# Hidden tiles of the routed experts copied out by ScalarE and gated by GpSimd, and a first half batch in two units

**Profiler page.** How to read it: one execution, slowest core, us unless ns; L and a number is a source line. 1 busy time by engine, 2 the same in 40 slices (tenths; PEclk the granted TensorE clock), 3 DMA queues, 4 the chain that set the end, 5 groups by cost and what they waited for, 6 DMA issues and landing times. The chain is left out here.

```text
span 718.7 us, 13390 instructions
## 1 busy us (share of the span) xinstructions
PE 640.3 (89%) x4598; PEld 258.1 (36%) x4598; DVE 555.6 (77%) x1321; ACT 426.6 (59%) x593; POOL 254.5 (35%) x441
## 2 busy tenths in 40 slices
PE   7777888889999899999999889999999789989874
PEld 3332222222434333433334323543334224425453
DVE  3176878888778887898888968878888888658465
ACT  1235467667466777564666766576766776675421
POOL 2444233330523512514322615454323305535221
PEclk8799999999999999999999989999999999999968
DMA  7212112113102214004012125004120050040020
GB/s 224 68 54 69 43 48 60 36 42 104 39 7 69 74 28 170 24 20 148 7 28 48 41 61 170 12 25 140 54 56 12 20 168 23 1 157 10 5 81 11
DMA packets 48662, 44.17 MB, mean 61 GB/s; under 512 B 9957, under 2 KB 45267, under 8 KB 47571
## 3 DMA queue, kind: packets, MB, share of 16 engines
q1 hardware_dynamic: 48595, 43.33, 20.0%
HBM read 35.01 MB, written 7.84 MB: 60 GB/s over the span
## 5 line engine op out<-in xcount | busy, mean ns | idle before, releaser
L1174 DVE TENSOR_REDUCE nmx<-psM 128x1 f32<-128x512 f32 (+3 forms) x608 | 372.4, 657 | 69.9 <-PE psM L898 51.7
L766 ACT ACTIVATE pT<-psS 128x1024 f32<-128x1024 f32 x288 | 294.5, 1023 | 158.2 <-PE psS L923 156.5
L934 PE MATMUL psO<-pT,vx 128*32 128x512 f32 x1152 | 153.6, 607 | 1.0 <-ACT pT L766 0.8
L923 PE MATMUL psS<-QT,KT 64*128 64x512 bf16 x576 | 111.4, 383 | 18.0 <-ACT pT L766 13.2
L683 POOL TENSOR_TENSOR hb<-hb,cb 128x512 f32<-128x512 f32 x63 | 79.4, 1270 | 125.2 <-DVEq L1277 103.3
L898 PE MATMUL psM<-KT,QT 56*128 56x512 bf16 (+3 forms) x768 | 114.3, 328 | 9.2 <-DVE nmx L1174 9.1
L979 PE MATMUL psY<-w,hb 128*128 128x128 f32 x480 | 74.2, 290 | 0.2 <-POOL hb L683 0.2
L974 PE MATMUL psX<-x2T,w 128*128 128x512 f32 (+1 forms) x128 | 69.5, 626 | 5.0 <-DVE hb L1268 3.4
L979 PEld LDWEIGHTS psY<-w,hb 128*128 128x128 f32 x480 | 61.1, 192 | 24.0 <-issue 22.0
L894 PE MATMUL psM<-tri,identb 64*128 64x128 bf16 (+2 forms) x704 | 58.8, 245 | 11.8 <-DVE nmx L1174 11.5
L829 ACT ACTIVATE hb<-psX 128x512 f32<-128x512 f32 (+1 forms) x72 | 41.0, 569 | 43.2 <-PE psX L974 40.8
(11 more groups left out here) (196 smaller groups left out, 602.0 us busy)
## 6 DMA issues: line engine op xcount, KB each, us to landing
cb<-c_scr SPq DMA_DIRECT2D x7, 2304.0 KB, 9.8
QT<-q_scr SPq DMA_DIRECT2D x192, 32.0 KB
q_scr<-qp SPq DMA_DIRECT2D x8, 384.0 KB, 2.4
QT<-nmp SPq DMA_DIRECT2D x192, 2.0 KB
o_scr<-osb SPq DMA_DIRECT2D x120, 18.0 KB
xt<-x SPq DMA_DIRECT2D x8, 256.0 KB, 3.0
xr<-x SPq DMA_DIRECT2D x7, 256.0 KB, 2.9
oT<-o_scr SPq DMA_DIRECT2D x7, 256.0 KB, 3.4
```

The source lines that it names most:

```text
L766: nc.scalar.activation(pT[:, n % SLOTS, :, QS * r:QS * (r + 1)], psS[:, :, :].rearrange("p k (h t) -> p (k h) t", t=QS), ACT.Exp, scale=fl ...
L923: m = mm(out[k], KT[side(k), b % 2, P * kt:P * (kt + 1)], QT[side(k), :, t0:t0 + QS], start=kt < i, stop=True)
L934: m = mm(psO[32 * r:32 * (r + 1), :], vx[:, b % 2, kt, :], pT[:, n % SLOTS, HR * r:HR * (r + 1), :], start=(kt == 0), stop=(kt == i))
L1174: v.tensor_reduce(cut[:, HS * k + heads[0]:HS * k + heads[-1] + 1], max_bank(b, n)[:, 0:len(heads) * (hi - lo)].rearrange("p (h k) -> p h ...
```

**Starting point.**

| what | value |
|---|---|
| time, median of 3 runs | 717.1 us (715.94 to 719.31) |
| the profiled execution's own time, its span | 720.47 us, 718.7 us |
| PE, DVE, ACT, POOL busy | 640.3, 555.6, 426.6, 254.5 us |
| ACT tanh to `hb`, L829, x72 | mean 569 ns |
| idle products in TensorE's order | 124 |
| mean granted clock of TensorE | 0.968 of full speed |

**Reference program.**

```python
def attn(x):                      # T = 1024, HD = 8
    q = rope((x @ Wq + bq).reshape(Bx, Tx, 16, 8)); k = rope((x @ Wk + bk)[:, :, None, :])
    v = (x @ Wv + bv)[:, :, None, :]
    att = softmax(where(causal, -inf, einsum('bthd,bThd->bhtT', q, k) / sqrt(8)))
    return einsum('bhtT,bThd->bthd', att, v).reshape(Bx, Tx, Cx) @ Wo + bo

def moe(xf):
    probs = softmax(xf @ router_w); topw, topi = top_k(probs, 2)
    combine = zeros((n, 8)).at[arange(n)[:, None], topi].add(topw)
    h = silu(einsum('nd,edf->nef', xf, w1)); ye = einsum('nef,efd->ned', h, w2)
    gate, up = split(xf @ shared_gate_up)
    shared = sigmoid(xf @ shared_gate_w) * (silu(gate) * up @ shared_down)
    return einsum('ne,ned->nd', combine, ye) + shared

x = x + layernorm(attn(layernorm(x)))
x = x + layernorm(moe(layernorm(x)))
```

**Modification.** Four things. The gate of the eight routed experts' hidden tiles, except in the last unit, leaves VectorE: ScalarE, after its tanh, copies the bank to one of three buffers `hc`, and GpSimd computes tanh times copy, then plus copy, in two operations. The first unit of four tiles becomes two of two tiles (the output units stay). For the first four tiles the query rows and maximum rows of one side are sent by SyncE and those of the other by ScalarE's queue. And the order strings of all engines are new; TensorE's holds 228 idle products in place of 124, and all other letters but those of the added unit occur as often as before.

```diff
-A_UNITS = [(b, HT * c, HT) for b in range(B) for c in range(2)]
+A_UNITS = [(0, 0, HT // 2), (0, HT // 2, HT // 2)] + [(b, HT * c, HT) for b in range(B) for c in range(2)][1:]
+COPIED = (0, 1, 2, 3, 4, 5, 6, 7)
+NC = len(COPIED)
+COPIES = 3
 ORDER = {
...
+        hc = sb("hc", [P, COPIES, BANK])
+        def copied(u, e):
+            return e in COPIED and u != LAST_U
+        def hidden_copy(u, e):
+            return hc[:, n_copied(u, e) % COPIES, 0:P * O_UNITS[u][2]]
...
+        def row_sides(engine, b, i):
+            if b == 0 and i < HT // 2:
+                return [0] if engine == "SP" else [1]
+            return list(range(SIDES)) if engine == "SP" else []
+        def query_rows(queue, engine, b, g):
+            u = A_OF[b, 2 * g]
+            t = slice(QUARTER * g, QUARTER * (g + 1))
+            t0 = QUARTER * g - P * A_UNITS[u][1]
+            for k in row_sides(engine, b, 2 * g):
+                for block, (a, _) in enumerate(BLOCKS):
+                    row = SIDE * k + D * block
+                    queue.dma_start(QT[row:row + D, :, t], q_scr[u % 2, a, side(k)].rearrange("(h j) t -> j h t", j=D)[:, :, t0:t0 + QUARTER]
+                                    ).then_inc(s[f"q_rows{g}"], 16)
+        def maximum_rows(queue, engine, b, i):
+            for k in row_sides(engine, b, i):
+                for a in range(PARTS):
...
 # GpSimd
+            def o_h(u, e, used):
+                if copied(u, e):
+                    k = n_copied(u, e)
+                    pool.wait_ge(s["h_copied"], after(k + 1))
+                    pool.tensor_tensor(hidden(u, e), hidden(u, e), hidden_copy(u, e), ALU.mult).then_inc(s["hp_steps"], 1)
+                    pool.wait_ge(s["hp_steps"], after(k + 1))
+                    pool.tensor_tensor(hidden(u, e), hidden(u, e), hidden_copy(u, e), ALU.add).then_inc(s["hp_done"], 1)
 # ScalarE, o_turn
-                act.wait_ge(s["hg_done"], after(G * (u - 1)))
+                act.wait_ge(s["ye_ps"], after(G * (u - 1)))
 # ScalarE, o_h, behind the tanh
+                if copied(u, e):
+                    act.wait_ge(s["hp_done"], after(n_copied(u, e) - COPIES + 1))
+                    copy(hidden_copy(u, e), psX[:, t], ACT.Copy).then_inc(s["x_read"], 1)
+                    act.wait_ge(s["x_read"], after(used + 1))
+                    act.sem_inc(s["h_copied"], 1)
 # VectorE, o_h
+                if copied(u, e):
+                    return
```

More of the change, by code:

```diff
@@ L137 @@
     "PE": """
[L138 to L147, removed]
@@ L148 @@
-        HSMVSSVIMSOMSHMSVMSVMSHMSVMSTIMHSMVMSYYMSVMSYHMSVMSYHMSVMSYOMSYHSVMSVHMSYYMYHSYYYMSVHMYOSVTYOSYHSYVS
-        YYVOSHSDSVDSDHSVSHSVIDSQEESVHSYYEWOWSWVSHYSVYYSHYSVHSYYOVOYHYYYYYYYODDDHHHYYHHHDQEEYYHYYYHEYHWHYWYWH
-        Y""",
-    "ACT": """
[L152 to L157, removed]
@@ L158 @@
-    "DVE": """
[L159 to L168, removed]
+        AIKIAIAIIKIIIIIIIIIIIIIIIIIIIIIIIIIIIAIIIIIIIIIIIKIIIAIIAMKIIIIIIIIIMIIIMITIMIIIAMKMIAIIIIITMAMISKMI
@@ new lines @@
+        IMIIMIISMIIIISVMSIMSMVTMSIAMVMKMIIIMIIIMIIIMSIMISIMISVMSTIMASMVMSIMVMIIAMSKIMSIIIIIIMSVTMSIIIIMSVMSI
+        IMSVMSIIMSVMSIIMSVMSIIMASVMSKMSVMSIIMSVMSTIMAVMIAMIIIMIIIMIIIMISMIIMSIMSVMSIKMSVMSIIIIIMSVTMSIOMSVIS
+        MIIIIMSVMSIIIISMVMSIIMSVMSIIIIMSVMSIIIIMIISMVMSIAMSVMTSIASVMSAMSVOMSOMTSVISIIIISVOSHMSVMHMSIMTIMHSMV
+        MHMSIMHMSVTMASMYYMSVMSYYMSVMSHMSVMTYSMYYYMSVMSHMSVMYYMSHMSVMYSMYHMSVYMSYTYMSVKMSYHMSVKMSOMSVYSYKMSVM
+        SAMSVMSASVMSKMSVTMSOSMVOMSHMSVHSHSMVOMSHMSVMHMSIIMISMVMSIMSVMSIMIYMSVTYMSHYMSVMYSMHSMVOMSYYYSVHMSYMH
@@ new lines @@
+        MYYMSVMSYYYSVMSYHMYYOSMVOMSHMSVHSYYOSTMVSHMSVTMSHMSVMSIMHMVTMASMAMSYYMSVMSHMSVMTYSMYYSMVSMYHSMVMYSMY
+        HSMVMYTSYMHMSVMSYYMSVHMSYYMSVMSKMSVMSYYMSTVMSYMYSVMSASVMSKMSVMSMOSMVSMSVSMSVMSMSVSTMSVMMOMSOMSVHMSII
+        IHSVOIMSHMSVMHMSIMHMSVMASMKMSVMSAMSVMSYYMSVYMSYTYMHSVMHMSYYMOMSVHMSYYHMSVMSYHMSVYMSYYMSVYSYYYTSVYMOS
+        OSVHSMSVAMSIIOSTMVSMHMSVMTSMKIISMVMSHMSVMHMSYMYHSVMTSMHSVMSMYYSVMSHMSVMYSMYYSMVTMSYYMSVMSHMSVMYSMHMS
+        VMSYYHMSVMSTYMYSVMSYYMSVMSYYMSVSMSVMSMOMSVIMSIIIISVMSIIMSTVMIIIMSIMISVISIIMSVMSIIMIOIMSVOMSHMSVHSIII
@@ new lines @@
+        HMSVOMSHMSVMHMSIMIIMSVTMSIIIIMSVMSIIMSVMSYYMSVMSHMSVMOMSYYYSVHMSYYMHMYYMSVMSHYSVYSYTYOYSVOSYHSVYSSVO
+        SHYSVHSYHSVHSDSDVSDHSVISIIIOIISVYDSYQEESVEWSYYHSVYYHSWWYYOYYSOVSHSVHSYYOVHYYDYYDYYDHHHDYHEHEEHYYWHWY
+        HYYYHYHQYW""",
+    "ACT": """
+        AAAKAAAARARRRRRRRRRRRRRRRKAAAAAAATTKTTATTSTTTTTTTTTTTTTTTTTTTTTTTTTTASSVSASAAASAVSSSSSSVSKASASSSSSSS
+        VSAASAASASSSSSSVSSSSKSASASSSSSSSVSSSSOOOOSASAAASASSSSOOOOSOASOASVSSOSHSAAHSAAHSHSHSASSSSSHSSSVSHSVSH
+        SSHSVHSSSSKSSVSSOOOOSSSSOOOOSKSVSAOSASOHSYHSYHSOYSHSYHSSVSSAASAASSHSSHSSSHOOOOSHHSVSSOOOOSOSOSHSHSOS
+        SHSYSYYSYHSHVASSSSHSSSSHSSHSSHSHSSSSVSSVSSSSVSSSKASASSVSSSOOOOSSSAASYYOOOOVSOYSYAOSAHSHSOSHSHSHSASSV
+        SSSSSHSHSSHSHHSSOOOOSVSSSOOOOSOSSOYYYSYHSSOSASHSASKSVSHSHSHSSHSSSSHSSSSSSHSVSHSVHSSSSVSSSSSSVSYYYYSS
+        SSOOOOSSSVSSOOOOSOSSOHSHSHSOSHSVHSSSSSSSSSHSSSVHOOOOSHSSHHSOOOOSOSSOSSSOSHSHSHSVHSSDYSYYYSHSSDSOOEQE
+        SESHSHOOSOSOSHSHSHOVDHHYYHYYDHEHEEHHHHHQYY""",
@@ new lines @@
+    "DVE": """
+        CCAACCHHHYHYHYHYHYHYYYYKAAAAKAAAAMMMMMTMMMMMKMMATMMAMMMMMMMMAMMAMMMMMMTMMMMMMMMMMMMMMMMMMKMTMMMMMMMM
+        MAMMAMMAMMMMTMMMMMMMMAMMMMMMMMMMMMMMMMMMMMKMTMMMAMMMMMMMMMMMMMMMMOAMMMMAMMMMTMMOMMMMMMOMMMMMMMMOMMMM
+        AMMMMMMMMMMOTOMMAMMAMMAMOMOTMMAMMMMMMMTMMMMMMMMMMMMMTMMMMMMMMMMMMMMMTMMMMMMMMMMMMMMMMMMMOMMHMTMMMKMM
+        HMMMMHHHHHHHHOOOMMMMKMMAMOOMMMAMMMMYTMMMMYOMMOMMMMMMYYYYYYYYYAMMMMAMMMMMMMMMMMMMOMMTMMMMMMMMMMMOOOMM
+        MMMMMMMMOOMMHMMHMMMMHHHHHHHHOMOMMMTYMMYMMTMMYYYYYYYYYMMMMMMMMTMMMMAMMMMMMMMMTMMMMMMMMMMMMMMMMTMMMMMM
+        MHMMHMMMMHHHHHHHHMMKMMMMMTMMMMMOYMMAMMMMAMMMOMMOOMMMMMAYMOOMMMTMMYYYYYYYYYMMMMMMOMOMMMMMMMMMMMMMMMMM
+        MMKMMMMMMMMOMMAMTMMMMMMMMMOMMOMMOMMHMMHMMHHHHHHHHMMOOMMTYYMMOYYYYYYYYYOMMAMMTMMMMMMMTMMMMMMMMMMMMMMM
+        MTMMMMMMMMMMMMMMMMMMMMMTMMMMMMMMMMHMMHMMHHHHHHHHMTMMMOMMMMMMYMMYMMYYYYYYYYYMMMMOMMOMMOMMMTMMMMMOOMMM
+        MMMMMMMOMMOMMMMMMMMMMMMMMMMTMMMMMMMOMMMMMMMMMMMOOOMMMMMMMMMOOMMMHTOOHHHHHHHHHYYYYYYYYYYYDODDDDOOODQE
+        EQOOWEWWWOOWHHDYDDHYDDHYYDHYHYEHYEHEYHYHYHHQYQYYWWWWW""",
@@ L169 @@
     "POOL": """
-        CAKKAAAAKKAAATATKKAAAATKKTAAAATAAAATAOAAOOTOATTYYYTYYYTYYTKKYTOYOYOKKOTYYYYYOTOYOOYYYTTYYYYTYYTYYTYY
-        TOKKOYOAAOATYYAYYYYTYOYYOYOOYTYKKYTTYYYAAAYTYTYYYTOOYOTOYYTYYYYOYYOYOYOYTYYDDYYYYOYOWOYOYYDYDYYYYYYY
-        YYYYWYY""",
+        CAKKAAAAKKAAAATKKTAAAATKKTAAATAKKTAAOATOAOTOAAATAHHTHHYTYHYYYHTYHYHHHYTKKOYOKOKOATAYAHHHHYHAYYYYTYOH
+        HYOYHOHHYOYHHTYTHYHTYHYYYHTYYHYHTHHYYKKTAAOAOOAYOTYHHHHHKYYYYYKTOHHYYHOHHYYOOTYYHATAHTAYHHHTYHYYYHYY
+        THHHYYTYOYOTOOHHHHHTYYYYYOHYOHOHOHHYYTYHHHYHDYODYOHOYYYYOHHWYHHHHHHHHHHHHHYYYDYDYYYYYYYYYYYYW""",
@@ L173 @@
     "SP": """
-        LLLLLCNNLALRRATRTRVLATVRLTVATLRVAOTLOVONTRVOOTVTTTRVTOVROVAOTVYNRVOTOOVOOTRVNOOTTVYTTRTVVOOVOTVNAVTR
-        RYOOOVOOTVNTYOOTVTARTRVVTOVOOTVNNNVTYVOOOTOOVTOOOYOOWOOYWY""",
+        LLLLLCLNNARLARTLTAVRTRVLTVATRVROLTVOOATRVNLTAVOTOLTTRTVVOROVOTVNRVTAOOOYVOOTRNVOOTTYVTTTRVVOTOVOAVRN
+        RTVYOOOVOOTVNTYOOTTVARTRTVVOTVOOVYTNVNNOOOVTOOVTOOOOOYWOOYYW""",
 }
@@ L321, in build @@
             "rt_steps", "ls_done", "ex_done", "cmb_done", "cT_done",
-            "c_written", "cb_done", "th_done", "hg_done", "hs_done", "ye_ps",
+            "c_written", "cb_done", "h_copied", "hp_steps", "hp_done", "th_done", "hg_done", "hs_done", "ye_ps",
             "e_stat", "e_mv", "e_veps", "e_rstd", "zn_done", "out_done",
@@ L334, in hidden, with n_copied, n_gated @@
             return hb[:, (G * u + e) % RING, 0:P * O_UNITS[u][2]]
+        def copied(u, e):
+            return e in COPIED and u != LAST_U
+        def n_copied(u, e):
+            return NC * u + sum(x < e for x in COPIED) if u != LAST_U else NC * u
+        def n_gated(u, e):
+            return G * u + e - n_copied(u, e)
+        def hidden_copy(u, e):
+            return hc[:, n_copied(u, e) % COPIES, 0:P * O_UNITS[u][2]]
         F_BANKS = [psM, psS]
@@ L385, in side @@
             return slice(SIDE * k, SIDE * k + n)
+        def query_rows(queue, engine, b, g):
[10 more added lines that the diff above has]
+                for a in range(PARTS):
+                    row = SIDE * k + ROW_MAX + a
+                    queue.dma_start(QT[row:row + 1, :, P * i:P * (i + 1)],
+                                    nmp[HS * k:HS * (k + 1), i % 2, a, :]).then_inc(s[f"nm_rows{i % 2}"], 16)
         block = ctx.enter_context(nc.Block())
@@ L439, in a_rows @@
                 sp.wait_ge(s[f"q_sent{c}"], after(16 * (u // 2 + 1)))
[L440 to L446, removed]
+                query_rows(sp, "SP", b, g)
             def turn_max(b, i, used):
@@ L455, in turn_max @@
                 sp.wait_ge(s["nm_steps"], after(4 * (NT * b + i) + 4))
[L456 to L460, removed]
+                maximum_rows(sp, "SP", b, i)
             def evac(b, i, used):
@@ L675, in o_x1 @@
```

(31 more changed lines are left out.)

**Predicted.** The prediction took TensorE to bound the kernel from 80 to 640 us. From 717.1 us it took 8 for the middle and 8 for the front and added 3 for idle products: 704 us, between 688 and 720.

**Effect.** Run time went up by 3.0%.

| | before | changed |
|---|---|---|
| time, median | 718.2 us | 740.3 us |
| ratio, 95% interval | | 1.0297 (1.0253 to 1.0341) |
| span of the profiled execution | 718.7 us | 734.7 us |
| DVE, ACT, POOL busy | 555.6, 426.6, 254.5 us | 547.8, 454.5, 397.6 us |
| PE busy, mean granted clock | 640.3 us, 0.968 | 654.2 us, 0.976 |

The account below looks back on a forecast made before the run.

Parts of the forecast that it names:

- GpSimd's 32 us a unit, in some 80, don't bound: GpSimd in each unit: nine experts at 3.8 us cost about 32 us of some 80 us, so it doesn't bound.
- VectorE is relieved of 36 us: VectorE: 56 gatings of 128x512 at 646 ns are taken off it, some 36 us.
- this relief is worth 8 us in the middle: From 80 to 640 us: half of some 17 us of TensorE's waits on VectorE maxima is won, 8 us.
- the two-tile first unit and two queues bring 8 us, kept to the end: Front: narrower first operations save about 4 us, six transfers per queue another 3 or 4; 8 us counted, kept.
- the 104 more idle products: TensorE: some 60 stand behind the first scores, 18 us at 0.30 us, mostly filling gaps; 3 us net cost.
- The prediction's case for a slower kernel, 724 us: GpSimd's late maximum splits cost 5 us, idle products 18, against 16 won; slower by over 0.5% had chance 0.14.

**Why the prediction was wrong.**

The main cause is that VectorE's small routing steps, most of which read two tensors from SBUF, stood still while GpSimd's new 1.27 us operations ran. The routing of the first seven units took 47.0 us, 28.9 before, on a path where VectorE goes in order: the maxima behind it came late, TensorE waited up to 5.4 us at a time, and its granted clock was 0.79 over 10 us of such a wait. With GpSimd's gates only held back until the routing was done the routing took 28.6 us, and the kernel 720.9 us in place of 740.3, ratio 1.0028 (0.9999 to 1.0057). With six like operations a unit put beside the routing in the kernel before, and nothing else, that kernel became 5.1% slower, some 36 us; some 10 of these were a late GpSimd that ScalarE waited for, and not the routing.

That is 19 of the 36 us between the 704 us forecast and the 740.3 measured. The other 17 us are missing with the gates held back too, most of them in the middle of the kernel, as told below.

The Trainium skill, "SBUF — State Buffer", section "Who interferes with whom", says that VectorE and GpSimd share one pair of ports as an exclusive lock: a VectorE instruction with two SBUF inputs and a GpSimd instruction that reads SBUF contend for it, whichever starts first keeps it to its end while the other is fully blocked, and a reduction doesn't contend. The traces agree: in the routing of unit 1 steps of 0.19 us took 0.92 to 1.19 us and ended 0.04 to 0.05 us after GpSimd's, and reductions between them kept 0.19 us.

Point by point:

- That GpSimd's 32 us a unit, in some 80, don't bound. This is the step that failed. It priced GpSimd by its own spare time and not by what its operations do to VectorE, a cost put at nothing: it measured 19.4 us. As a bound of GpSimd it was about right: with the gating cut to 8 columns the kernel took 715.7 us, 0.7% less than with it whole but held back.
- That VectorE is relieved of 36 us. The gates took 38.0 us off it, but its busy time fell by 7.8 us (555.6 to 547.8). The routing stretches of the eight units gave 22.6 us of it back (55.0 us, 32.4 before); with the gating held back busy time fell by 25.1 us.
- That this relief is worth 8 us in the middle. No run shows such a gain. With the gating held back, TensorE's waits on maxima over the run were 4.3 us, 20.6 before. But from the eighth tile's end to the last one's they fell from 10.5 to 3.4 us only, the waits on ScalarE's exponentials rose from 7.8 to 13.1 us, and TensorE stood still for 31.2 us in all, 26.6 before. A wait that went was replaced by others. As units, queues, idle products and orders changed too, no run tells what the relief alone is worth.
- That the two-tile first unit and two queues bring 8 us, kept to the end. The first maximum product came 9.5 us earlier (27.75 for 37.25 us), and the eighth tile was done 16.1 us earlier with the gating held back (200.5 for 216.6 us). But from there to the last tile's end TensorE then had 32 output products, 7 hidden and 4 query products more to do, 9.1 us of its time. Some 7 us are a true lead, by this account. That stretch took 18.3 us longer than before (473.5 for 455.2 us), so the lead was gone at the last tile (674.0 for 671.7 us); why the 9 us beyond the work put off were lost is open.
- That the 104 more idle products, some 60 of them behind the first scores, cost 3 us net. 87 of them stand there (156 for 69), a miscount. That they mostly fill gaps is borne out: with 58 fewer the changed kernel took 739.1 us, and the one with the gating held back 718.8 us in place of 720.9 (0.8% by the ratios to the kernel before, 0.9946 for 1.0028), while the part from the eighth to the last tile kept its length. A cost of 3 us isn't contradicted.
- The prediction's case for a slower kernel, 724 us, had the right engine and the wrong path: it looked for GpSimd's lateness, in its splits of the maxima, and for the idle products. What was slow was VectorE beside a busy GpSimd. 740.3 us lies above the range.

What the kernel would be without contention in the last unit too, where the routing took 8.1 us for 3.5 even with the gating held back, wasn't tried.

**What to carry to other kernels.**

Work moved to GpSimd is priced twice: by its own time, and by every small VectorE step with two SBUF inputs that it overlaps, each of which can grow to the length of the GpSimd operation. Before moving it, look in the timeline for chains of such steps that others wait behind, and keep long GpSimd operations out of them; one wait did that here and gave back 2.6%. When busy time falls by less than what was taken away, compare the mean duration of every other group of that engine first. And a wait that a change removes is not yet time gained: add up all waits of the bounding engine over the same stretch, before and after.

**What the runs showed of the hardware.**

- A VectorE step of 128x32 with two SBUF inputs mostly takes 0.19 us and up to 1.32 us beside GpSimd operations of 1.27 us; GpSimd's own mean stayed at 1.27 us. Steps of one reduction (at most 0.19 us in every run), and the maxima from PSUM (mean 657 ns before and after), weren't touched.
- One kind of step with a single SBUF input was stretched too, the multiply and add `eg<-eg` of 128x4 or 128x2: 0.17 us, but 1.13 us in unit 3 and 1.18 us in the last unit of the changed kernel.
- Time lost in the routing cost about its own length: 18.4 us of longer stretches went with 19.4 us in the changed kernel, and 23.6 us with some 26 us in the kernel before with a busy GpSimd, once the 10 us of its lateness are taken off. That run had a mean granted clock of 0.949, 0.968 without; what the clock adds was not tested by itself.
